# One table for the rows gathered in the second convolution of a fused graph network

**Profile.** The page is one execution under the profiler, slowest core; times in us unless marked ns, Lnnn a source line. Parts: engine busy times, 40 slices in busy tenths (PEclk is TensorE's granted clock), DMA queues, the critical chain, the costliest instruction groups (busy, mean ns, idle before and its releaser), DMA issues. The chain is left out here.

```text
span 4378.0 us, 49897 instructions
## 1 busy us (share of the span) xinstructions
PE 2655.8 (61%) x9455; PEld 1677.7 (38%) x9455; DVE 2909.2 (66%) x6750; ACT 1000.4 (23%) x2688; POOL 3233.5 (74%) x2545
## 2 busy tenths in 40 slices
PE   5744888888886757664788887331266610455554
PEld 3322444444454545443555555331144410222221
DVE  8983777777777999996799998221277720344443
ACT  0001222222222333331344443000011100222221
POOL 5777888888867777772888885776356678788887
PEclk9975888888885565555555555555555555555555
DMA  8211222222224555554444443111134422111111
GB/s 221 50 34 43 64 62 61 62 63 64 64 58 120 134 134 134 132 133 87 102 115 115 115 112 91 16 16 14 12 112 120 120 50 18 39 41 40 41 41 32
DMA packets 530971, 337.05 MB, mean 77 GB/s; under 512 B 349181, under 2 KB 472234, under 8 KB 530677
## 3 DMA queue, kind: packets, MB, share of 16 engines
q1 hardware_dynamic: 283045, 230.98, 18.4%
q0 software_dynamic: 141504, 63.14, 10.5%
q10 hardware_dynamic: 106382, 42.54, 4.1%
HBM read 188.88 MB, written 152.61 MB: 78 GB/s over the span
## 5 line engine op out<-in xcount | busy, mean ns | idle before, releaser
L731 POOL DMA_INDIRECT out_rows<-l_o,l_ixe x400 | 497.7, 1244 | 207.0 <-issue 183.1
L835 PE MATMUL banks<-place,sort_hiT 125*125 125x400 f32 x800 | 411.5, 649 | 29.6 <-DVE sort_hiT L787 29.3
L710 PEld LDWEIGHTS banks<-w_sb,n_z 128*125 128x125 f32 x1600 | 320.8, 309 | 140.1 <-issue 129.4
L2330 PE MATMUL banks<-ident,l_h 125*64 125x125 f32 x400 | 92.4, 412 | 460.7 <-DVE l_h L232 460.6
L724 POOL DMA_INDIRECT c_g<-qs_dst_by_edge,c_ixj x200 | 273.7, 1369 | 115.2 <-issue 108.5
L718 POOL DMA_INDIRECT t_g<-h_by_edge,t_ix x200 | 251.0, 1255 | 124.6 <-ACT t_ix L1496 74.0
L710 PE MATMUL banks<-w_sb,n_z 128*125 128x64 f32 x1600 | 338.7, 399 | 0.0
L372 POOL DMA_INDIRECT xq<-in_x,src_i x200 | 250.6, 1253 | 99.6 <-issue 99.6
L1125 POOL DMA_INDIRECT sorted_edges<-rec,c_ixp x200 | 261.3, 1306 | 67.6 <-issue 60.2
L718 POOL DMA_INDIRECT c_x<-in_x,c_ixd x200 | 251.1, 1255 | 65.1 <-issue 60.3
L718 POOL DMA_INDIRECT c_words<-node_words,c_ixs x200 | 252.5, 1263 | 60.9 <-issue 55.8
(11 more groups left out here) (397 smaller groups left out, 6983.4 us busy)
## 6 DMA issues: line engine op xcount, KB each, us to landing
n_x<-in_x SPq DMA_DIRECT2D x100, 224.0 KB
n_xb<-in_x SPq DMA_DIRECT2D x100, 224.0 KB
out_rows<-n_o SPq DMA_DIRECT2D x100, 224.0 KB
terms<-zeros ACTq DMA_DIRECT2D x3, 5943.4 KB
sort_src<-src_by_tile SPq DMA_DIRECT2D x50, 244.1 KB
sort_hi<-hi_by_edge SPq DMA_DIRECT2D x50, 244.1 KB
out_rows<-l_o,l_ixe POOLq DMA_INDIRECT x400, 3.9
terms<-t_tr SPq DMA_DIRECT2D x50, 127.0 KB
```

Source lines behind the costliest of these rows:

```text
L710: ins = pe.matmul(bank[7][0:P, (h * U + u) * C:(h * U + u + 1) * C], self.Z[h][:, tile_at(u)], w4_sb[:, :], start=False, stop=h * U + u == ...
L731: pool.indirect_dma_start(out=table, out_offset=bass.IndirectOffsetOnAxis(ap=ix[:, u:u + 1], axis=0), in_=rows_sb[:, u * f:(u + 1) * f], i ...
L835: ins = pe.matmul(self.sel[0:P, a, 0:HALF], self.hiT[b][:, i * P:(i + 1) * P], place[:, a * HALF:(a + 1) * HALF], start=True, stop=True)
L2330: ins = pe.transpose(lane(bank[4 * a + i][0:C, 0:CE], u), rU(H[a])[:, i * U + u, :], ident[0:P, 0:P])
```

**Starting point.**

| what | value |
|---|---|
| time, median of 3 runs | 4386.54 us (4382.37 to 4393.27) |
| time of the profiled execution | 4379.74 us |
| span of the profile | 4378.0 us, 49,897 instructions |
| TensorE busy | 2655.8 us (61%) |
| VectorE busy | 2909.2 us (66%) |
| ScalarE busy | 1000.4 us (23%) |
| GpSimd busy | 3233.5 us (74%) |
| software DMA queue (the gathers and scatters) | 141,504 packets, 63.14 MB |
| first and last bounded gather start | 1327.1 and 1995.0 us |

**Task.**

```python
def _L0_gnn_ref(x, edge_index, W3, b3, W4, b4):
    def _sgconv(x, W, b, src, dst, n):
        ...
        norm = dinv[s] * dinv[d]
        msgs = norm[:, None] * x[s]
        agg = jax.ops.segment_sum(msgs, d, num_segments=n)
        return agg @ W.T + b
    src, dst = (edge_index[0], edge_index[1])
    n = x.shape[0]
    h = jax.nn.relu(_sgconv(x, W3, b3, src, dst, n))
    return _sgconv(h, W4, b4, src, dst, n)
...
h = jnp.maximum(_layernorm(x, axis=-1), 0.0)
x = x + _L0_gnn_ref(h, edge_index, L0_gnn_W3, L0_gnn_b3, L0_gnn_W4, L0_gnn_b4)
```

**Patch.** The two tables become the halves of one table `qs` of 50,000 rows: the sums in rows 0 to 24,999, the own rows behind them. The index of an edge becomes `JD`, or `JD` plus the edge's number where `JD` is 25,000; it is worked out once at the stage's start on VectorE, in two passes over 125 x 200 values, and ScalarE waits for it. The own rows are no longer loaded ahead of the gather, the gather has no bound and fetches all of its rows, and GpSimd waits for the transposes of two chunks ago instead of for the load. The loads of the nodes' rows come first in the DMA queue's turn.

```diff
--- before.py
+++ after.py
@@ -97,7 +97,8 @@
         return w
 
     by_edge = lambda n: nc.dram_tensor(n, [E, C], f32).ap()
-    h1, x_dst, qs_dst, q_own, x1_own = (by_edge(n) for n in ("h1_by_edge", "x_dst_by_edge", "qs_dst_by_edge", "q_own_by_edge", "x1_own_by_edge"))
+    h1, x_dst, x1_own = (by_edge(n) for n in ("h1_by_edge", "x_dst_by_edge", "x1_own_by_edge"))
+    qs = nc.dram_tensor("qs_by_edge", [2 * E, C], f32).ap()
 
     base_src = by_edge("base_by_place")
     delta_src = nc.dram_tensor("delta_by_place", [E + P, C], f32).ap()
@@ -157,6 +158,7 @@
         dinv_d = sb("dinv_d", [P, T])
         w_s, patch_at, none_f = sb("w_s", [P, T]), sb("patch_at", [P, T]), sb("none_f", [P, 2 * U2])
         own, rcnt = sb("own", [P, T]), sb("rcnt", [P, T])
+        edge_f, qs_at = sb("edge_f", [P, T]), sb("qs_at", [P, T])
         counts = [sb(f"count{k}", [1, 2], i32) for k in range(LISTS + 2)]
         gi_i, dend_i = sb("gi_i", [P, T], i32), sb("dend_i", [P, T], i32)
         srcS_end, x3_i, place2_i = (sb(n, [P, T], i32) for n in ("srcS_end", "x3_i", "place2_i"))
@@ -504,6 +506,7 @@
 
                     dve.tensor_copy(head[:, :, SRC], key[0][:, :])
                     link(dve.tensor_copy(head[:, :, END], edge_i[:, :]))
+                    dve.tensor_copy(edge_f[:, :], edge_i[:, :])
                     link(dve.tensor_scalar(head[:, :, END], head[:, :, END], -2.0 * E, None, ALU.add))
                     link(dve.tensor_tensor(out=head[:, :, END], in0=head[:, :, END], in1=tmp[:, :], op=ALU.mult))
                     link(dve.tensor_scalar(head[:, :, END], head[:, :, END], 2.0 * E, None, ALU.add))
@@ -917,9 +920,9 @@
                         if exists(CHUNKS, m, k - 1):
                             c, b, q = 2 * m + k - 1, (k - 1) % 2, m + (k - 1) // 2
                             sp.wait_ge(ql_r, c + 1)
-                            sp.dma_start(chunk_rows(q_own, c), r3(QL[b])).then_inc(ql_stored[b], 16)
+                            sp.dma_start(chunk_rows(qs, c + CHUNKS), r3(QL[b])).then_inc(ql_stored[b], 16)
                             sp.wait_ge(q_r, c + 1)
-                            sp.dma_start(chunk_rows(qs_dst, c), r3(QO[b])).then_inc(q_stored[b], 16)
+                            sp.dma_start(chunk_rows(qs[0:E, :], c), r3(QO[b])).then_inc(q_stored[b], 16)
                             sp.wait_ge(x1_r, c + 1)
                             sp.dma_start(chunk_rows(x1_own, c), r3(X1[b])).then_inc(x1_stored[b], 16)
 
@@ -1101,7 +1104,7 @@
             s_, v_, sd_, rs_ = ([sb(f"c2_{n}{b}", [P, U]) for b in range(2)] for n in ("sum", "var", "std", "rstd"))
             S = [sb(f"c2_s{b}", [C, CE]) for b in range(2)]
             ixj, ixp = ([sb(f"c2_{n}{b}", [P, U], i32) for b in range(2)] for n in ("ixj", "ixp"))
-            q_in, got, xd_in, rec_in, sent, h_stored, x_stored = (sems(f"c2_{n}") for n in ("q_in", "gathered", "xd_in", "rec_in", "rec_sent", "h_stored", "x_stored"))
+            got, xd_in, rec_in, sent, h_stored, x_stored = (sems(f"c2_{n}") for n in ("gathered", "xd_in", "rec_in", "rec_sent", "h_stored", "x_stored"))
             ix_r, rec_r, gT, s_r, s_back, y_r, centred, squared, var_r, std_r, h_r, base_r = (sem(f"c2_{n}") for n in (
                 "ix_ready", "rec_head", "gT", "scanned", "sums_back", "y", "centred", "squared", "var", "std", "h", "base"))
             dl, m1 = sem("c2_link"), sem("c2_zero")
@@ -1113,9 +1116,10 @@
                         c, b, q = 2 * m + k, k % 2, m + k // 2
                         if exists(CHUNKS, m, k):
                             pool.wait_ge(ix_r, c + 1)
-                            pool.wait_ge(q_in[b], q * 16 + 16)
+                            if exists(CHUNKS, m, k - 2):
+                                pool.wait_ge(gT, c - 1)
                             pool.sem_inc(pool_went_on, 1)
-                            gather_some(pool, G[b], C, qs_dst, ixj[b], got[b], E)
+                            gather(pool, G[b], C, qs, ixj[b], got[b])
                         if exists(CHUNKS, m, k - 1):
                             b, q = (k - 1) % 2, m + (k - 1) // 2
                             pool.wait_ge(rec_r, c)
@@ -1132,13 +1136,6 @@
 
                 @block.sync
                 def _(sp):
-                    def load_q(m, k):
-                        if exists(CHUNKS, m, k):
-                            b = k % 2
-                            if exists(CHUNKS, m, k - 2):
-                                sp.wait_ge(gT, 2 * m + k - 1)
-                            sp.dma_start(r3(G[b]), chunk_rows(q_own, 2 * m + k)).then_inc(q_in[b], 16)
-
                     def load_xd(m, k):
                         if exists(CHUNKS, m, k):
                             b = k % 2
@@ -1147,9 +1144,8 @@
                             sp.dma_start(r3(XD[b]), chunk_rows(x_dst, 2 * m + k)).then_inc(xd_in[b], 16)
 
                     def turn(m, k):
-                        load_q(m, k + 2)
+                        nodes.load_x(sp, m, k + 2)
                         load_xd(m, k + 1)
-                        nodes.load_x(sp, m, k + 2)
                         if exists(CHUNKS, m, k - 1):
                             c, b = 2 * m + k - 1, (k - 1) % 2
                             sp.wait_ge(h_r, c + 1)
@@ -1170,7 +1166,9 @@
                     for b in range(2):
                         ins = dve.memset(S[b][:, :], 0.0)
                     ins.then_inc(m1, 1)
-                    dve.wait_ge(m1, 1)
+                    dve.scalar_tensor_tensor(out=qs_at[:, :], in0=head[:, :, JD], scalar=float(E), in1=edge_f[:, :], op0=ALU.is_ge, op1=ALU.mult).then_inc(m1, 1)
+                    dve.wait_ge(m1, 2)
+                    dve.tensor_tensor(out=qs_at[:, :], in0=qs_at[:, :], in1=head[:, :, JD], op=ALU.add).then_inc(m1, 1)
                     K = 6
 
                     def turn(m, k):
@@ -1214,12 +1212,14 @@
 
                 @block.scalar
                 def _(act):
+                    act.wait_ge(m1, 3)
+
                     def gather_index(m, k):
                         if exists(CHUNKS, m, k):
                             b = k % 2
                             if exists(CHUNKS, m, k - 2):
                                 act.wait_ge(got[b], (m + k // 2) * (16 * U))
-                            act.activation(ixj[b][:, :], head[:, bass.ds((2 * m + k) * U, U), JD], ACT.Copy).then_inc(ix_r, 1)
+                            act.activation(ixj[b][:, :], qs_at[:, bass.ds((2 * m + k) * U, U)], ACT.Copy).then_inc(ix_r, 1)
 
                     def record(m, k):
                         if exists(CHUNKS, m, k):
```

**Estimate beforehand.** VectorE was taken to bound the touched second convolution, its steady part unchanged. Filling savings of 1.5 and perhaps 2 us, against two passes of about 0.5 us each, gave -2 to -4 us: 4383 us, range 4355 to 4394 us.

**After the run.** The edit hardly moved the run time (-0.46%).

The kernel after takes 4367.95 us (median of 5 runs, 4364.3 to 4372.0) against 4387.21 us of the kernel before, timed beside it (5 runs, 4382.37 to 4393.27). The ratio is 0.9954, with a 95% interval of 0.9942 to 0.9965: faster by 15 to 25 us. The profiled execution after took 4372.0 us.

The account below looks back on a forecast made before the run.

Parts of the forecast that it names:

- VectorE sets the pace of the second convolution: Second convolution, 1326 to 2027 us: VectorE, busy 101 of 110 us, sets some 14 us per chunk; GpSimd is busy 85.5.
- TensorE's transposes of the scanned sums: Steady second convolution: named as one of VectorE's small waits, which have nothing to do with the gathers.
- The saving of a gather: Second convolution, GpSimd: up to 0.36 us a gather, 73 us over 200, which become GpSimd's idle time.
- The filling of the stage: Start of second convolution: first four gathers 1.5 us, load perhaps 2 us, against two new VectorE passes of about 0.5 us each.
- The sum is -2 to -4 us: Second convolution: net of the filling's savings and the two new VectorE passes, with the steady state unchanged; predicted 4383 us.
- faster by over 0.3%: Whole kernel: outcome class given chance 0.25, against 0.67 for within 0.3% and 0.08 for slower by over 0.3%.
- GpSimd set the pace of the second convolution: Second convolution: GpSimd more than a follower, gain up to VectorE's idle share, 56 us: 4330 us; no separate chance.
- the gathers, which now move all rows, hold up VectorE's scan: Second convolution: late rows make the scan wait 0.5 us in each of 50 chunks, 25 us: 4412 us; no separate chance.

**Why the prediction was right on the range and wrong on the cause.**

**VectorE sets the pace of the second convolution: right.** Its busy time stayed at 101 of 110 us while GpSimd's fell from 85.3 to 81.8, and the stage went from 677.1 to 674.9 us between the first and the last chunk. With the changed work and all other tiles in their old places it took 674.0 us. The prediction said 2 to 4 us less; 2 to 3 us came. One of its readings was off, without effect: it put a small wait down to TensorE's transposes of the scanned sums, and the row behind it (6.0 us in 500 us) names VectorE's own preceding addition. Part of GpSimd's saving shows as a wait for ScalarE's index copies, 20.9 us in 500 us of the stage, that the kernel before didn't show.

**The saving of a gather: mis-sized, without effect.** It was put at up to 0.36 us a gather, 73 us in all, from a group mean of 1369 ns against 1255 ns, and from the shorter idle time. The mean after is 1315 ns, so the gathers lost 10.6 us and not 22.8 us of busy time; the shortest went from 1267 to 1208 ns. Their idle time grew from 115.2 to 136.3 us, since GpSimd only follows.

**The filling of the stage: right in sum, wrong in its terms.** The small gain was expected while the stage fills, as 1.5 us from the first four gathers and 2 us from the dropped load, less two passes of 0.5 us (they took 0.37 and 0.52 us); no row stood behind the 2 us. The first chunk gained nothing: from VectorE's first clearing of the stage to TensorE's first transpose of gathered rows it was 12.4 us before and 12.5 us after. The first gather started 1.3 us earlier after that clearing and the four gathers took 0.4 us less, but TensorE started 3.7 us after the fourth instead of 1.9 us. The next two chunks followed sooner: from VectorE's first to its third addition of this stage's sums (`c_y`) it was 27.7 us before (27.4 to 28.1 us in all nine profiles with the old work), 25.1 us after, and 24.2 us with the new work and the other tiles in their old places. From the third to the last it was 649.4 us before and 649.7 us after. So the stage's saving lies in its filling, and its steady part gained nothing, as forecast; that its size came out right is partly luck, since the named terms brought the first chunk nothing.

**"The sum is -2 to -4 us": this step failed.** This sum of the forecast ended with the stage that the change touches, although the diff itself allocates two tiles ahead of nearly all others, and so moves them. Against the forecast of 4383 us, 3.5 us below the time before, 4367.95 us were measured, and "faster by over 0.3%" had been given a chance of 0.25. The time lies in the stated range of 4355 to 4394 us by luck: that range made room for another course of the touched stage, and no term of it stood for the stages that gained. The main cause of the measured 19 us is the place of the tiles in SBUF, not the work: with the old work, and pads that shift tiles in the stage of the segment maxima and in the last stage alone, the kernel took 4365.35 us against 4382.86 us (ratio 0.9959, 0.9945 to 0.9973), which is the whole gain. With the new work and all other tiles in their old places it took 4382.69 us against 4383.73 us (0.9996, 0.9987 to 1.0006), which is no gain that can be measured.

**How a place makes a stage faster** was shown for the last stage, 9 of the 15 us that the two late stages gained. GpSimd paces it with four gathers and four scatters a chunk; VectorE starts on a chunk's rows when its gathers have landed, while GpSimd scatters another chunk. With the tile that the gathers fill moved from 32 to 96 bytes past a multiple of 256, the stage went from 598.1 to 588.6 us. VectorE then starts on the rows 1.76 us after the last gather's end instead of 1.85 us, since the semaphore that marks their landing is set that much earlier, and its mask pass (`l_big`) begins soon enough within the second scatter to run in 0.40 us; begun later it takes 0.8 us, pushes the next VectorE pass (`l_xc`) onto the start of the third scatter, and that scatter takes 1.60 us instead of 1.19 us. That happened in 32 of 43 steady chunks before and in 8 of 43 with the tile moved. 24 chunks of 0.41 us are 9.8 us, an estimate from these numbers. The tiles behind the moved one lay 4096 bytes later in that run; a shift of theirs alone was not run. With the same tile at a multiple of 256 the stage took 587.5 us. Why rows land earlier at one place than at another wasn't found: the gathers' packets of 4096 bytes take 284 to 291 ns in all builds. In the stage of the segment maxima (6.0 us, and 4.5 us with pads alone) the cause was shown to be the place of its tiles, and moving either the scatters' source or the tile of the awaited load alone wasn't enough; the mechanism there stays open.

**The two ways named for another outcome** didn't happen. One had GpSimd set the pace of the second convolution, at 4330 us; the stage went on at VectorE's pace. The other had the gathers, which now move all rows, hold up VectorE's scan, at 4412 us; VectorE's idle time ahead of the scan stayed at 4.0 us in 500 us (4.1 us before).

**What to carry to other kernels.**

A diff that allocates anything ahead of other tiles changes the places of all of them, and that alone moved this kernel by 0.4%. Before crediting a change with a gain of this size, compare the lengths of the stages that it does not touch; if they moved, run the old work in the new places and the new work in the old ones. Where GpSimd's indirect transfers pace a stage, look for bimodal durations of one instruction (0.40 or 0.8 us, 1.19 or 1.60 us) and for what runs on VectorE at that moment: a shift of a tenth of a microsecond was worth 0.2 us a chunk.

**What the runs showed of the hardware.**

- An indirect scatter of GpSimd and VectorE hinder each other, by when they start. In the last stage the mask pass `l_big` (one tensor of SBUF, cast from 8 bits), begun within a scatter, ran in 0.40 us when it began up to 0.56 us after the start of a scatter, and in 0.7 to 0.9 us when it began 0.59 us after it or later (both happen between); then it ended 0.24 us after the scatter. No scatter was long (1.6 us against 1.19 us) that did not start inside `l_xc`, which reads two tensors of SBUF, and each that did was. The Trainium skill, page SBUF — State Buffer, section Who interferes with whom, names both kinds: `tensor_scalar` in its two-port modes, and VectorE instructions with two SBUF inputs against a GpSimd instruction that reads SBUF. By that rule the trace agrees for the later starts; whether `l_big` runs in such a mode, no row says. That section of the Trainium skill has the first to issue block the other for the whole instruction; `l_big` begun in the first half microsecond of a scatter was not held up, and there the measurement decides.
- The start of rows in SBUF changes how long a scatter's packets take: 254 ns at 32 bytes past a multiple of 256, 231 ns at 96 past, 209 ns at 0 (packets of 3340 to 3844 bytes, last stage), without a gain in that stage's time (596.9 us at 96 past and 600.1 us at 0, against 598.1 us). The Trainium skill, page DMA: Bandwidth & Descriptors, section How a descriptor splits into AXI transactions, counts 32-byte beats from boundaries of 256 bytes; an estimate from it is 9, 11 and 8 beats for a row. The best place agrees, and the order of the other two doesn't: the measurement decides.
- In the last stage VectorE starts on gathered rows 1.83 to 1.86 us after the last gather's end with the target at 32 bytes past a multiple of 256 (six profiles), and 1.75 to 1.77 us at 96 past or at 0 (five profiles). It is the landing that moves: its semaphore is set 1.71 to 1.74 us and 1.63 to 1.65 us after the gather, and VectorE starts 0.12 us later in each.
